# Windowed attention with the transpose of P on VectorE and DMA in place of TensorE

## The edit

VectorE transposes P in 32x32 blocks within SBUF (a new `p_turn`), so that each window's 32 keys of a half lie on the window's 32 partitions. Eight DMAs a tile (`p_move`) put the two halves of a window's 64 keys under each other on 64 partitions of `pw`. The PV then runs on 64x64 tiles whose rows are the keys of one window, windows 0 and 1 above and 2 and 3 below; V is copied into that layout for all heads at once. The copy by ScalarE is gone. Every engine's list of steps for a frame has a new order, and the feed-forward network runs up to three frames behind the newest projections. The output projection's weights are loaded in one DMA.

```diff
-AHEAD = 2
+AHEAD = 3
-WO_LOADS = 64
+WO_LOADS = 16
+MOVES = 16 * 2 * WINS
-        vw = sb("vw", [P, 2, WINS, CH])
+        vw = sb("vw", [P, 2, 2, INNER])
-        pT = sb("pT", [P, PAIRS, P])
+        pT = sb("pT", [P, 2, CH])
+        pw = sb("pw", [P, 2, CH])
...
@@ sync: bands
-                for ab in range(2):
-                    low, head = ab * DH, slice(ab * CH, (ab + 1) * CH)
-                    for w in range(1, WINS):
-                        sp.dma_start(vw[low:low + BAND, s, w], v[(w - 1) * WIN:(w + 1) * WIN, s, head]).then_inc(vw_in[s], 16)
...
+                for w in range(1, WINS):
+                    low = w // 2 * BAND
+                    sp.dma_start(vw[low:low + BAND, s, w % 2], v[(w - 1) * WIN:(w + 1) * WIN, s]).then_inc(vw_in[s], 16)
+                sp.dma_start(vw[WIN:BAND, s, 0], v[0:WIN, s]).then_inc(vw_in[s], 16)
+                if s:
+                    sp.dma_start(vw[0:WIN, 1, 0], v[P - WIN:P, 0]).then_inc(vw_in[1], 16)
+
+            def p_move(q, s):
+                sp.wait_ge(pv_done, q * 2 + (s + CR))
+                sp.sem_inc(pw_free, 1)
+                sp.wait_ge(tr_done, q * 2 + (s + 1 + CR))
+                for w in range(WINS):
+                    for half in range(2):
+                        low = w // 2 * BAND + half * WIN
+                        sp.dma_start(pw[low:low + WIN, w % 2], pT[w * WIN:(w + 1) * WIN, half]).then_inc(pw_in, 16)
...
@@ scalar
-            def pt_copy(q, s):
-                act.wait_ge(pturn_done, q * 2 + (s + 1 + CR))
-                act.wait_ge(pv_done, q * 2 + (s + CR))
-                nc.scalar.activation(pT[:].rearrange("p (b c) t -> p b (c t)", b=2), po[:], ACT.Copy).then_inc(pt_copied, 1)
...
@@ vector
+            def p_turn(q, s):
+                dve.wait_ge(norm_done, q * 2 + (s + 1 + CR))
+                dve.wait_ge(pw_in, (q * 2 + s) * MOVES + CR)
+                nc.vector.transpose(pT[:].rearrange("p k (h j) -> p h k j", j=WIN), pr[:, s].rearrange("p c (a k j) -> p (c a) k j", a=2, j=WIN)).then_inc(tr_done, 1)
...
@@ tensor
-            def p_turn(q, s):
-                pe.wait_ge(norm_done, q * 2 + (s + 1 + CR))
-                for c in range(PAIRS):
-                    last = nc.tensor.transpose(PO[c // 4][:, c % 4 * P:(c % 4 + 1) * P], pr[:, s, c, :], ident[:])
-                last.then_inc(pturn_done, 1)
-
             def outputs(q, s):
                 pe.wait_ge(vw_in[s], q * VW_PER_TILE[s] + (VW_PER_TILE[s] + CR))
-                pe.wait_ge(pt_copied, q * 2 + (s + 1 + CR))
+                pe.wait_ge(pw_in, (q * 2 + s) * MOVES + (MOVES + CR))
                 pe.sem_inc(pv_begun, 1)
-                for c in range(4):
-                    for w in range(WINS):
-                        col = slice(c * P + w * WIN, c * P + (w + 1) * WIN)
-                        for g in range(2):
+                for c in range(PAIRS):
+                    for w in range(2):
+                        col = slice(c * BAND + w * WIN, c * BAND + (w + 1) * WIN)
+                        for m in range(2):
+                            rows = slice(m * BAND, (m + 1) * BAND)
                             for ab in range(2):
-                                rows, to, pair = slice(ab * DH, (ab + 1) * DH), (g + ab) % 2 * DH, c + 4 * g
-                                last = mm(PO[ab][to:to + DH, col], vw[rows, s, w, pair * DH:(pair + 1) * DH],
-                                          pT[rows, pair, w * WIN:(w + 1) * WIN], start=True, stop=True, skip_group_check=True)
+                                at = ab * CH + c * DH
+                                last = mm(PO[m][ab * DH:(ab + 1) * DH, col], vw[rows, s, w, at:at + DH],
+                                          pw[rows, w, (2 * c + ab) * WIN:(2 * c + ab + 1) * WIN], start=True, stop=True, skip_group_check=True)
                 last.then_inc(pv_done, 1)
...
@@ the frame's list on VectorE, new (those of the other engines are reordered in the same way)
+                if one:
+                    guard(q - 1, 1)
+                    maxima(q - 1, 0)
+                    shifted(q - 1, 0)
+                    newton(q - 1, 1)
...
+                if one:
+                    p_turn(q - 1, 0)
...
+                if one:
+                    p_turn(q - 1, 1)
...
```

More of the change, by code:

```diff
@@ L250, in _ @@
         def _(sp):
-            for s in vw_in:
+            for s in vw_in + [pw_in]:
                 sp.sem_inc(s, CR)
@@ new lines, in next_qk, with next_v, next_wo, next_w1 @@
+            def next_qk(q, k):
+                L = q // B
+                sp.wait_ge(chunk_done, L * (6 * NT) + (k + 1 - 6 + CR))
+                load_qk(L, k)
+            def next_v(q):
+                sp.wait_ge(chunk_done, q * 12 + CR)
+                load_v(q // B)
+            def next_wo(q):
+                sp.wait_ge(wo_done, q * 2 + CR)
+                load_wo(q // B)
+            def next_w1(q):
+                sp.wait_ge(f_hgb, q * 2 + CR)
+                sp.wait_ge(f_hab, q * 2 + CR)
+                load_w1(q // B)
@@ new lines, in next_w2, with begins, frame @@
+            def next_w2(q):
+                sp.wait_ge(f_z, q * 2 + CR)
+                load_w2(q // B)
+            def begins(p):
+                return isinstance(p, int) and 0 < p < DEPTH * B and p % B == 0
+            def frame(q):
+                ahead, new, one, two = (has(q + 1), has(q), has(q - 1), has(q - 2))
+                if one:
+                    p_move(q - 1, 0)
+                if ahead:
+                    if begins(q + 1):
+                        next_qk(q + 1, 0)
+                        next_qk(q + 1, 1)
+                if new:
+                    bands(q, 0)
+                if one:
+                    if begins(q - 1):
+                        next_w1(q - 1)
+                if ahead:
+                    if begins(q + 1):
+                        next_qk(q + 1, 2)
+                        next_qk(q + 1, 3)
+                if one:
+                    p_move(q - 1, 1)
+                if two:
+                    if begins(q - 2):
+                        next_w2(q - 2)
+                if ahead:
+                    if begins(q + 1):
+                        next_v(q + 1)
+                if new:
+                    bands(q, 1)
+                    if begins(q):
+                        next_wo(q)
@@ L377, in _ @@
             sp.wait_ge(zeroed, 2)
+            load_w1(0)
+            load_wo(0)
+            load_w2(0)
+            q = -1
             for L in range(DEPTH):
[L379 to L382, removed]
+                loop = max(L * B + 3, 2)
+                end = (L + 1) * B - 1
+                for f in range(q, loop):
+                    frame(f)
+                with sp.Fori(loop, end) as f:
+                    frame(f)
+                q = end
+            for f in range(q, DEPTH * B + 2):
+                frame(f)
             for i in range(4):
@@ L514, in frame @@
             def frame(q):
-                ahead, new, one, two = (has(q + 1), has(q), has(q - 1), has(q - 2))
+                new, one, two, three = (has(q), has(q - 1), has(q - 2), has(q - 3))
+                if three:
+                    ffn_rstd(q - 3)
+                if new:
+                    load_x(q, 0)
+                if one:
+                    rotate(q - 1, 0, 1)
+                    rotary_sum(q - 1, 1, 0)
+                if two:
+                    normalise(q - 2, 1)
+                if one:
+                    rotary_sum(q - 1, 1, 1)
+                if three:
+                    ffn_gated(q - 3, 0)
+                if one:
+                    rotary_sum(q - 1, 1, 2)
+                if three:
+                    ffn_residual(q - 3)
+                if new:
+                    load_x(q, 1)
+                if three:
+                    ffn_gated(q - 3, 1)
                 if one:
@@ L524, in frame @@
                 if new:
[L525 to L534, removed]
                     rotary_sum(q, 0, 2)
                     rotary_sum(q, 0, 3)
[L537 to L549, removed]
+                    rotate(q, 0, 0)
             pool.wait_ge(s_pT, B)
@@ L562, in _ @@
         def _(act):
[L563 removed]
+            for s in (yT_ready, sq_done, ln_done, y0_done, t_copied, v_done, exp_done, o_copied,
                       f_yT, f_ss, f_gelu, f_hTc):
@@ L731, in frame @@
             def frame(q):
-                ahead, new, one, two = (has(q + 1), has(q), has(q - 1), has(q - 2))
+                new, one, two, three = (has(q), has(q - 1), has(q - 2), has(q - 3))
+                if one:
+                    square(q - 1, 0, 1)
+                if two:
+                    exps(q - 2, 0)
+                if three:
+                    o_copy(q - 3, 1)
+                if two:
+                    t_copy(q - 2, 1, 0)
+                if one:
+                    y_copy(q - 1, 1)
+                    square(q - 1, 0, 2)
@@ new lines, in frame @@
+                if two:
```

(240 more changed lines are left out.)

180 lines of the change are left out of this document (24 added, 156 removed).

## The computation

```python
for i in range(6):
    x = attn_layer(shift_tokens(x), Wqkv[i], q_scale[i], k_scale[i], Wo[i]) + x
    x = ffn_layer(shift_tokens(x), ln_g[i], ln_b[i], W1[i], b1[i], W2[i], b2[i]) + x
# in attn_layer: q, k l2-normed, scaled, rotated; each window of 32 queries sees
# its own 32 keys and the 32 before (64 keys, causal)
sim = einsum('bhwie,bhwje->bhwij', bq, bk2) * 8.0      # masked
attn = softmax(sim, -1)                                # P
out = einsum('bhwij,bhwje->bhwie', attn, bv2)          # PV
return out.transpose(0, 2, 1, 3).reshape(b, n, 1024) @ Wo
```

## Where the time went without the edit

| what | value |
|---|---|
| time, median of 3 | 3366.69 us (3366.36 to 3369.27) |
| profiled execution: its own time | 3367.3 us |
| its span | 3365.5 us |
| mean granted TensorE clock | 0.984 |
| busy: TensorE / VectorE / ScalarE / GpSimd | 3244.6 / 2574.7 / 2387.6 / 2484.7 us |
| P transposes on TensorE (L1242) | 1536, 199.1 us busy |
| PV matmul records (L1255) | 24576, 398.2 us busy |
| copies of P-transposed by ScalarE (L688) | 192, 195.6 us |
| copies of V by DMA (L329 ff.) | 1152 of 128 KB and 576 of 64 KB, median 2.3 and 2.0 us to landing |

### Profiler output for the unedited kernel

How to read it: one execution, slowest core, us unless ns; L and a number is a source line. 1 busy time by engine, 2 the same in 40 slices (tenths; PEclk the granted TensorE clock), 3 DMA queues, 4 the chain that set the end, 5 groups by cost and what they waited for, 6 DMA issues and landing times. The chain is left out here.

```text
span 3365.5 us, 161808 instructions
## 1 busy us (share of the span) xinstructions
PE 3244.6 (96%) x64406; PEld 2382.4 (71%) x64406; DVE 2574.7 (77%) x3610; ACT 2387.6 (71%) x4352; POOL 2484.7 (74%) x2081
## 2 busy tenths in 40 slices
PE   5589999999999999999999999999999999999996
PEld 4247777777777777777777777777777777777775
DVE  5268787787878778787787878778787877878784
ACT  2257777777777777777777777777777777777774
POOL 2567777777777777777777777777777777777773
PEclk8789999999999999999999999999999999999998
DMA  5022222232222232222222222222222222222221
GB/s 143 27 64 64 62 62 58 59 91 61 65 62 59 58 84 68 62 65 60 59 76 76 60 62 65 58 78 74 59 63 62 62 70 82 58 59 64 63 60 50
DMA packets 156366, 221.85 MB, mean 66 GB/s; under 512 B 31099, under 2 KB 56841, under 8 KB 156325
## 3 DMA queue, kind: packets, MB, share of 16 engines
q1 hardware_dynamic: 156324, 221.31, 24.6%
HBM read 28.20 MB, written 4.24 MB: 10 GB/s over the span
## 5 line engine op out<-in xcount | busy, mean ns | idle before, releaser
L487 POOL TENSOR_TENSOR rsum<-rsum,rn 128x1024 f32<-128x1024 f32 x384 | 726.7, 1903 | 415.5 <-DVE rn L948 415.4
L479 POOL TENSOR_TENSOR rsum<-prod 128x512 f32<-128x512 f32 x768 | 971.8, 1276 | 40.1 <-DVE prod L925 28.3
L925 DVE TENSOR_TENSOR prod<-gp,tables 128x1024 f32<-128x1024 f32 x768 | 920.0, 1218 | 58.1 <-ACT sq L655 44.5
L1207 PE MATMUL gp<-wqkv,yT 128*128 128x512 f32 x1536 | 800.2, 603 | 1.5 <-DVE prod L925 0.9
L655 ACT ACTIVATE sq<-gp 128x512 f32<-128x512 f32 x768 | 459.6, 598 | 171.0 <-PE gp L1207 146.4
L493 POOL TENSOR_TENSOR pr<-pr,pinv 128x1024 f32<-128x1024 f32 x192 | 365.2, 1902 | 211.4 <-DVE pinv L971 211.4
L663 ACT ACTIVATE qT<-tp 128x512 f32<-128x512 f32 x384 | 229.3, 597 | 394.3 <-PE tp L1217 394.0
L1217 PEld LDWEIGHTS tp<-ident,rsum 128*128 128x128 f32 x3072 | 368.6, 142 | 163.0 <-ACT qT L663 63.6
L932 DVE TENSOR_REDUCE n<-sq 128x16 f32<-128x1024 f32 x384 | 457.2, 1211 | 23.6 <-ACT sq L655 23.6
L1217 PE MATMUL tp<-ident,rsum 128*128 128x128 f32 x3072 | 468.9, 276 | 5.4 <-POOL rsum L487 4.0
L1262 PEld LDWEIGHTS zp<-wo,oT 128*128 128x128 f32 x3072 | 375.3, 193 | 92.4 <-issue 91.7
(11 more groups left out here) (234 smaller groups left out, 4826.6 us busy)
## 6 DMA issues: line engine op xcount, KB each, us to landing
vw<-v SPq DMA_DIRECT2D x1152, 128.0 KB, 2.3
vw<-v SPq DMA_DIRECT2D x576, 64.0 KB, 2.0
wqkv<-in_L_ffn_Wqkv SPq DMA_DIRECT2D x24, 256.0 KB, 3.6
wqkv<-in_L_ffn_Wqkv SPq DMA_DIRECT2D x6, 512.0 KB, 4.4
wo<-in_L_ffn_Wo SPq DMA_DIRECT2D x24, 128.0 KB, 2.9
x<-in_L_attn_x SPq DMA_DIRECT2D x4, 512.0 KB, 8.0
out<-x SPq DMA_DIRECT2D x4, 512.0 KB, 4.5
vw<-in_L_ffn_W SPq DMA_DIRECT2D x1, 2046.0 KB
```

The source lines that it names most:

```text
L479: nc.gpsimd.tensor_tensor(rsum[:, c].rearrange("p (h x d) -> p h x d", x=2, d=DH // 2), straight, crossed[:, :, ::-1, :], ALU.add).then_in ...
L487: nc.gpsimd.tensor_tensor(both, both, rn[:, 2 * i * HPC:(2 * i + 2) * HPC, None].to_broadcast([P, 2 * HPC, DH]), ALU.mult).then_inc(rot_do ...
L925: nc.vector.tensor_tensor(prod[:, c % 2].rearrange("p (w h d) -> p w h d", w=2, d=DH), G[c % 2][:, None, :].to_broadcast([P, 2, CH]).rearr ...
L1207: last = mm(G[c % 2], yT[:, s, 0:P], wqkv[:, CHUNK_COL[c]:CHUNK_COL[c] + CH], start=True, stop=True)
```

## Expected

TensorE was taken to bound the steady stretch: 3367 us, less 169 for the P transposes taken off it, plus 10 for a longer drain, gave 3208 us, between 3170 and 3290; faster by over 0.2% was given 0.88.

## Timing with the edit

Change in run time: +2.0%.

The kernel after takes 3433.3 us (3431.65 to 3435.86, 4 runs) against 3366.65 us beside it. The ratio is 1.0197, with a 95% interval of 1.0179 to 1.0215: it is 2% slower. The profiled execution took 3435.86 us, its span was 3434.1 us and its mean granted clock 0.978 (0.984 before).

A forecast was written before the change was run, and what follows sets the result against it.

The forecast's parts named there:

- TensorE bounds, so its removed slots come off the time: Steady stretch: TensorE busy throughout, 32.66 us a frame; removing the P transposes from it saves 169 us over 96 frames.
- The slot of 0.88 us: On TensorE, eight P transposes, from their start to the next matmuls' start, cost 0.88 us, twice a frame.
- VectorE fits: Two added transposes raise VectorE's work from about 25.9 to 28.3 us a frame, against a TensorE frame of 30.9 us.
- The transpose's price of 1.22 us: Each VectorE transpose of P was priced like its other 128x1024 passes, 1.22 us.
- the named way to a slower time: VectorE transposes at 2.44 us plus a kept 3.28 us wait: 34.1 us a frame, about 3500 us; slower given 0.09.
- VectorE's waits: Uncertainty above the sum: one 3.28 us wait for the FFN's scale, if kept whole, would bring VectorE to 31.6 us.
- The moves through DMA: Moves of transposed P have about half a frame to land, so they should cost latency rather than time.
- The longer drain: At the kernel's end, later stages run a frame further behind; 10 us allowed.
- the PV's slot: On TensorE, the PV keeps its matmuls' count and shape and its 2.07 us slot, although its order over tiles changes.

## Looking back

### Why the prediction was wrong

The prediction said 3208 us, faster, by TensorE's work taken away; measured were 3433.3 us, 2% slower than before.

**The main cause.** TensorE's own work fell as forecast, by 1.71 us a frame, but in the new order TensorE waits 2.15 us a frame in one stretch, the hand-over from the attention to the feed-forward network, where before it was busy throughout. By the spans: work fell from 32.66 to 30.95 us a frame, 96 times 1.71 or 164 us less; waits rose by 96 times 2.15, 206 us; start and drain grew from 230 us (3365.5 - 96 x 32.66) to 256 us (3434.1 - 96 x 33.10). The sum is +68 us, and the spans differ by 68.6.

**Why it waits there.** The projections of q, k and v come in six blocks of columns, called chunks. A chain over four engines leads from the fourth chunk on TensorE over squares (ScalarE), norms and their lower bound, the guard (VectorE), logarithm (ScalarE), Newton steps (VectorE) and rotation (GpSimd) to the transpose of the new q on TensorE, its turn. Before, the rotation ended 8.8 us after that chunk began (1706.57 to 1715.34), and TensorE had 10.1 us of work until it reached the turn (at 1716.67). After, the rotation ends 11.2 us after it (1714.49 to 1725.67), and TensorE has only 9.1 us of work there (11.24 us from chunk to turn, less the 2.15 of waits). The chain grew by 2.4 us and its cover shrank by 1.0. Of the 2.4 us, 1.5 are two small VectorE steps that took 0.70 and 1.17 us where 0.18 us was usual; of the 1.0 us, 0.88 is a set of P transposes that had stood between chunk and turn. Two more steps that TensorE needs hang on the same chain: VectorE's update of x stands behind the guard in its list, ScalarE's copies of the feed-forward input behind the logarithm. When the two small steps were made short, the rotation ended 0.59 us before the turn, and yet a frame fell only from 33.10 to 32.65 us, since the update and the copies then held TensorE.

**The step that failed** is "TensorE bounds, so its removed slots come off the time", with nothing in the sum for the new order of the lists. The slot of 0.88 us was sized well. What was missed is that the removed work had been useful as cover. In the old order, with the transposes put on VectorE and no DMA moves, so that the PV multiplies blocks that are not in their places, the kernel took 3303.7 us, a ratio of 0.9793: of the 1.76 us a frame taken from TensorE, 0.76 came off the frame. One of the two slots gave nothing at its place: the centring matmul of the feed-forward network began 1.32 us after the turn ahead of it with the transposes between them and 1.32 us after it without, as it waited for ScalarE's copies. Putting another chunk there instead only moved the wait to VectorE's product, and that kernel took 3325.71 us. The kernel after takes 130 us more than the old order without moves (3433.3 against 3303.7); these are the price of the new order, the moves and the new layout of V together. The new order with P still transposed by TensorE was not run, so no run gives the price of the order alone.

**VectorE fits** was right about load. VectorE works 30.2 us a frame (182.68/200 of 33.10); less the 1.9 us by which its small steps grew, that is the 28.3 us that were forecast. With its transpose cut to a thirty-second, the kernel after took 3438.66 us, no less, though VectorE was relieved of 197 us. The transpose's price of 1.22 us was right (1.23 us), so the named way to a slower time, a transpose at twice a normal pass, did not happen: the time came out slower by another way.

**VectorE's waits**, which the prediction left as uncertainty, have one term it did not name. Two of its 128x32 steps, 0.22 and 0.19 us before, now take 0.69 and 0.67 us in the mean: they start while GpSimd is in an instruction and end with it. In the order before, GpSimd was mostly idle at that moment: in the frame shown it had been idle for 2.50 us when its rotation began at 1713.44, right behind these steps. With these steps written as reductions of one input, which leaves out the bound and the refinement, they took 0.19 us and the kernel 3397.49 us, so the time that they are held by GpSimd costs some 36 us of the 225 us by which the forecast missed. The Trainium skill, SBUF — State Buffer, section "Who interferes with whom", says that a VectorE instruction with two SBUF inputs contends with a GpSimd instruction that reads SBUF, that a `tensor_scalar` can do so in a two-port mode, and that whichever then issues first holds the shared pair of ports for its whole instruction while the other is blocked. The traces agree: the two steps ended 0.04 and 0.06 us behind GpSimd's instruction. No run here shows which mode the first of them, a `tensor_scalar`, ran in.

**The rest is the order.** With the small steps short and the transpose cut to 128x32, the kernel still took 3375.53 us, a ratio of 1.0010. Putting VectorE's update ahead of the second norms and the guard and ScalarE's copies ahead of the logarithm, with most of the copy of V left out, brought that kernel to 3343.09 us. In the complete kernel after, putting the first gate matmul of the feed-forward network ahead of the turn of the new q brought 3414.94 us. In both, part of the wait reappeared further down the same chain. So the place of the loss is shown, and that it gives way to edits there; that a list exists with all of the 2.15 us covered is not.

**The moves through DMA** cost latency and not time, as far as the rows show: TensorE's PV matmuls wait 6.9 us for them in the whole kernel, 4.05 of it ahead of the last PV, and the PV's slot stayed 2.00 us. The change in the old order with the moves was not tried. **The longer drain**, allowed 10 us, came as 26 us of start and drain together, and most of it at the start: the first PV began at 227.87 us instead of 217.31, and the two frames behind it took 77.86 us instead of 65.47, in part at a lower granted clock (0.92 to 0.95 between 230 and 308 us, where before it was 1.00). From the last PV to the end it is 38.0 us, and was 37.5.

### What to carry to other kernels

Work taken from a busy engine is worth its slot only if nothing waited behind it: look at what other engines do during that slot, and whether the next step of the list needs it. Compare, for each chain that leaves an in-order engine and comes back, its length with the work the engine has in between; where the two are close, a removed step or a new step on the chain becomes a wait. And in three kernels here a wait that was filled at one place came back, in part or longer, further down the list, so weigh the whole chain and not the one gap.

### What the runs showed of the hardware

A VectorE transpose of 128x1024 f32 in 32x32 blocks took 1.23 us within SBUF, as long as an elementwise pass of that size (1.22 us). Small VectorE steps of 0.18 us took up to 1.30 us beside GpSimd, inside their duration and not as idle time, while the transposes (1.226 to 1.237 us) and the reductions put in place of the small steps (at most 0.19 us) kept their times. The PV took 2.00 us for 128 matmul records whether the four 64x64 tiles were visited one way or the other.
